# Block 2's attention begins at 1.70 of the block count in place of 1.94

**Trace summary.** The page is one execution under the profiler, slowest core; times in us unless marked ns, Lnnn a source line. Parts: engine busy times, 40 slices in busy tenths (PEclk is TensorE's granted clock), DMA queues, the critical chain, the costliest instruction groups (busy, mean ns, idle before and its releaser), DMA issues.

```text
span 2407.1 us, 49156 instructions; the slowest of 8 cores (2385.4 to 2407.1 us)
## 1 busy us (share of the span) xinstructions
PE 2225.0 (92%) x15318; PEld 995.8 (41%) x15318; DVE 1211.3 (50%) x2307; ACT 1237.7 (51%) x1517; POOL 307.5 (13%) x327
## 2 busy tenths in 40 slices
PE   5869989998999989999999999999999999989996
PEld 2423444444444434444444445444434344344443
DVE  5533547634584446735366353563335642338546
ACT  3123235333555356554676657777667777652012
POOL 3110022100220011100111002110010100011012
PEclk9878899999999999999999999999999999999998
DMA  9999786796467843467434673345853345623584
GB/s 185 174 182 178 251 195 158 163 261 211 116 177 203 276 154 119 131 220 240 129 115 136 224 244 125 111 123 188 263 160 97 121 160 189 189 75 123 190 285 164
DMA packets 143650, 421.60 MB, mean 175 GB/s; under 512 B 15600, under 2 KB 27888, under 8 KB 143088
## 3 DMA queue, kind: packets, MB, share of 16 engines
q1 hardware_dynamic: 130272, 364.98, 47.3%
q0 software_dynamic: 13136, 53.48, 13.7%
HBM read 410.01 MB, written 58.72 MB: 195 GB/s over the span
## 4 chain that ended last, share of the span: by engine, by line
PE 75%; DVE 9%; DMA 8%; issue 5%; ACT 2%; DVEq 0%; SPq 0%; POOL 0%; ACTq 0%; POOLq 0%
PE F L913 28%; PE F L915 17%; PE S L874 10%; PE O L890 9%; PE S L913 3%; DMA w<-wgu 3%; DMA w<-wb 2%; PE F L898 2%; ACT at L795 2%; DMA wb<-w 2%; DVE st L1133 1%; PE F L903 1%; PE F L1022 1%; DVE st L1134 1%; DMA kvd<-h 1%
## 5 line engine op out<-in xcount | busy, mean ns | idle before, releaser
L795 ACT ACTIVATE at<-S 128x1024 bf16<-128x1024 f32 (+3 forms) x1152 | 1033.4, 951 | 730.4 <-PE S L874 729.1
L913 PE MATMUL F<-fq,w 128*128 128x512 bf16 x1864 | 448.6, 388 | 18.7 <-DMA w<-wgu 13.8
L874 PE MATMUL S<-qh,kv 64*128 64x512 bf16 (+1 forms) x2240 | 334.0, 369 | 14.9 <-ACT at L795 10.8
L731 POOL TENSOR_TENSOR rs<-ve,half 128x1 f32<-128x1 f32 x160 | 101.5, 635 | 1465.3 <-DVE ve L1138 1457.7
L890 PE MATMUL O<-at,kv 128*64 128x512 bf16 (+1 forms) x2240 | 278.7, 368 | 10.0 <-DVE at L1268 8.3
L913 PEld LDWEIGHTS F<-fq,w 128*128 128x128 bf16 x1864 | 172.8, 99 | 262.1 <-issue 102.6
L1358 DVE SCALAR_TENSOR_TENSOR sg<-F,sg 128x512 f32<-128x512 f32 x175 | 120.8, 690 | 285.8 <-ACT sg L826 281.1
L915 PE MATMUL F<-fq,w 128*64 128x512 bf16 x1840 | 229.9, 392 | 14.5 <-DMA w<-wgu 13.7
L913 PE MATMUL F<-w,h 128*128 128x512 bf16 x932 | 222.9, 382 | 5.4 <-DMA w<-wb 2.8
L826 ACT ACTIVATE sg<-F 128x512 f32<-128x512 f32 x175 | 104.9, 599 | 176.9 <-PE F L913 126.7
L874 PEld LDWEIGHTS S<-qh,kv 64*128 64x128 bf16 x2240 | 78.4, 94 | 249.1 <-issue 238.4
(11 more groups left out here) (187 smaller groups left out, 2191.0 us busy)
## 6 DMA issues: line engine op xcount, KB each, us to landing
w<-wb SPq DMA_DIRECT2D x400, 512.0 KB, 4.6
kv<-kvd SPq DMA_DIRECT2D x280, 256.0 KB, 3.5
w<-wgu POOLq DMA_DIRECT2D x60, 512.0 KB, 9.4
w<-ad SPq DMA_DIRECT2D x36, 512.0 KB, 4.8
XOUT<-x SPq DMA_DIRECT2D x32, 512.0 KB, 5.3
x<-XIN SPq DMA_DIRECT2D x28, 512.0 KB, 7.1
wb<-w SPq DMA_DIRECT2D x28, 512.0 KB, 7.3
wb<-wd POOLq DMA_DIRECT2D x12, 512.0 KB, 51.0
```

The costliest lines, as they stand in the source:

```text
L731: e.tensor_tensor(out=G.rs[J % JOBS][:], in0=G.ve[J % JOBS][:], in1=G.half[:], op=ALU.pow).then_inc(G.lp, 1)
L795: a.activation(out=G.at[g % ATS][:, :, 0:n], in_=G.S[g % 2][:, :, 0:n], func=AF.Sigmoid, scale=0.5).then_inc(G.sa, 1)
L874: mm = t.matmul(G.S[g % 2][:, h, 0:512 - q0], keys[r, p % 4 * 128:p % 4 * 128 + 128], Q[r, q0:512], start=True, stop=True)
L913: return t.matmul(out, fixed, moving, start=start, stop=stop)
```

**Timings so far.**

| | us |
|---|---|
| median of 3 runs | 2413.93 (2410.7 to 2430.22) |
| the profiled execution | 2408.85 |
| its span on the slowest core | 2407.1 |
| TensorE busy | 2225.0 (92%) |
| ScalarE busy | 1237.7 (51%) |
| VectorE busy | 1211.3 (50%) |
| GpSimd busy | 307.5 (13%) |

**Reference program.**

```python
# layer 0: causal attention with a sigmoid in place of the softmax, 16 heads of 64
h = layernorm(x); Q, K, V = h*sign(bv_q), h*sign(bv_k), h*sign(bv_v)
attn = where(causal, sigmoid(Q @ K.T * SCALE * 4.0), 0)
x = x + attn @ V
# layer 0: gated feed-forward, hidden 3072, int weights / 127
h = layernorm(x); x = x + (silu(h @ wg.T) * (h @ wu.T)) @ wd.T
# layer 1: attention without softmax in a band of 256, then a layer norm
q, k, v = split(layernorm(x) @ W_qkv + b_qkv)
x = x + layernorm((q @ k.T / scale * band_mask) @ v) * ln_w + ln_b
# layer 1: activations rounded to 8 bits, ternary weights 1024 x 1024
h = layernorm(x); x = x + round_clip(h) @ w.T + bias
```

**Patch.**

`AHEAD[b]` is how far ahead of the whole block count the attention of block b + 1 begins. It is 0.06 for all blocks; the change makes it 0.3 for block 2. So the attention of block 1 has the stretch 1.12 to 1.70 in place of 1.12 to 1.94, the attention of block 2 has 1.70 to 2.94 in place of 1.94 to 2.94, and the preparation of block 2 has 1.25 to 1.58 in place of 1.49 to 1.82. No instruction is added or removed; the order changes.

```diff
-AHEAD = (0.06,)*8
+AHEAD = (0.06, 0.3) + (0.06,) * 6
```

**Forecast.** The prediction took TensorE, busy 92% of the span, to bound the kernel. From 2413.9 us it took 6.5 for denser attention, added 5 for token loads and took 4.5 for the hand-over: 2408 us, range 2394 to 2424.

**After the run.** Slower: a run takes 0.74% more time than it did.

The kernel became slower: 2430.02 us in the median against 2413.17 us (16 runs each), a ratio of 1.0074 (95% interval 1.0059 to 1.0089), about 18 us. In some executions of either kernel the cores of one die run at a lower clock and the time is some per cent longer; every ratio here leaves those out. The forecast was 2408 us, range 2394 to 2424.

What follows compares the result with a forecast made beforehand.

Steps and rivals of the forecast that it cites:

- TensorE bounds the kernel: Whole kernel: TensorE busy 92% of the span, same work after; time moves only through its waits and granted clock.
- attention of block 1, put where TensorE starves: Gate/up stage of block 0: 12 more attention steps cost nothing there and are saved later, -6.5 us.
- The granted clock near 0.8: Gate/up stage of block 0, about 95 to 255 us: clock read while TensorE waits 21.5 us for weights.
- the token loads in the full gate/up stage: Block 0's gate/up stage: block 2's 2.1 MB at 181 GB/s is 11.6 us, half counted for slack, about +5 us.
- the sum: Whole kernel: 2413.9 - 6.5 + 5 - 4.5 = 2408 us.
- the first norm of block 1 waits less: Hand-over from block 0 to 1: one or two of four waits, 12.2 us in all, should go, -4.5 us.
- The case that the prediction gave for a slower kernel: Block 0's gate/up stage: loads, chunks, half the stores, 3.9 MB, 21 us less 6.5, 2428 us; slower at 0.04.

**Why the prediction was wrong.**

The main cause of the slower time is that the two stores of block 2's keys and values, 1 MB each, moved with the preparation into block 0's down stage, where TensorE needs a new 512 KB weight tile for each down step. Shown by adding the parts one at a time to the kernel before, with the attention left where it was:

| block 2's parts made early | ratio | 95% interval |
|---|---|---|
| token loads | 1.0010 | 0.9999 to 1.0021 |
| token loads, norm and transposes | 1.0018 | 1.0008 to 1.0028 |
| all of it, the two stores too | 1.0061 | 1.0039 to 1.0083 |
| nothing early, block 1's attention denser | 0.9985 | 0.9972 to 0.9998 |
| the change as made | 1.0074 | 1.0059 to 1.0089 |

The stores are the largest step, 0.43 points or about 10 us (5 to 16 by the two intervals); the down stage alone was 9.8 us longer with them (51.0 against 41.1 us in the mean of the cores), and a weight tile took 10.9 us to land in place of 4.8. The changed kernel shows the same: in and near that stage TensorE waited 11.5 us for weights in the mean of the cores, 4.1 behind the store of the values and 7.4 behind that of the keys, against 2.1 us before.

Point by point:

- That TensorE bounds the kernel, so that the time moves only through its waits and its clock, held: the changed kernel's TensorE does the same work, and was busy for 94 of the 120 us from 240 to 360 us in place of 110.
- That attention of block 1, put where TensorE starves, is free and saves 6.5 us: the mechanism held. With the denser attention alone the kernel was 3.6 us faster (0.15%, interval 0.5 to 6.7 us, so the size isn't refuted), and the gate/up stage of block 0 was as long as before, 132.4 us, with 12 more steps in it. The granted clock near 0.8 that was read for this stage is that of two of the eight cores (0.77 and 0.78 from 110 to 240 us); the others had 0.89 to 0.92.
- That the token loads in the full gate/up stage cost 5 us, half of their share of the bandwidth: alone they cost 2.4 us, with an interval that reaches zero, and with norm and transposes early too 0.18%, 4 us. The changed kernel without their bytes took 1.0052 in place of 1.0074, with overlapping intervals. What the sum left out here is a wait. The loads, issued into full DMA engines, took 43.8 us in the median to land, and VectorE waited 15 us for them in its own order (slowest core):

```profile
DVE st L1133 <- DMA x<-XIN: 15.0, 2, 11.2
```

TensorE in turn waited 7.3 us, in two pieces, for evictions of the gate's results behind it. But with the preparation early and its two stores late VectorE waited 11.8 us for the tokens as well, and that kernel was only 0.18% slower than the kernel before.

- That the first norm of block 1 waits less once its attention ends sooner, saving 4.5 us, failed. The waits that it was read from, four of 12.2 us on one line of a helper, are mostly in other places: one of 5.2 us is at 582 us, far behind this hand-over, and of the other three, 7.1 us between 310 and 365 us, 4.7 are the transposes ahead of the band attention (their outputs go to `kl`). The transposes of the first norm waited 2.4 to 2.5 us before and 2.8 us after, on every core. With only the attention made denser they waited 0.5 to 1.9 us, so about 1 us was there to gain, and in the changed kernel, where block 2's attention follows at once, nothing. In the timeline, before and after, the first line of each pair is the band attention's:

```profile
314.17 1.01 PE L898 MATMUL F<-idb,xnt 128*128 128x128 bf16 x8 [4.40 <-DVE xnt L1144]
...
359.07 0.61 PE L898 MATMUL F<-idb,xnt 128*128 128x128 bf16 x8 [2.40 <-DVE xnt L1144]
```

```profile
349.77 0.96 PE L898 MATMUL F<-idb,xnt 128*128 128x128 bf16 x8 [4.04 <-DVE xnt L1144]
...
390.79 1.01 PE L898 MATMUL F<-idb,xnt 128*128 128x128 bf16 x8 [2.80 <-DVE xnt L1144]
```

- The stores were put at nothing in the sum, and this is the step that failed most: with 10 us for them it comes to 2418 us, slower and not faster. The preparation was costed by what it puts into the stage where it begins, not by what it puts where it ends. The case that the prediction gave for a slower kernel did count half of the stored bytes, in the gate/up stage and at 181 GB/s, and came to 2428 us: near the measured 2430, but by luck, as both stores went out behind that stage, at 272 and 293 us. What they cost is time on the engines: 1 MB took 11.6 and 12.0 us in the down stage, about 87 to 90 GB/s, in packets of under 2 KB, while 512 KB weight tiles land in 4.8 us each, several in flight.
- In the kernel before they were issued at 306 and 316 us, between the down stage and the value products, where few weight loads are due: none of TensorE's waits from 308 to 365 us is for a DMA, on any core. The tail of the preparation stood in the gap between two streaming stages.

The Trainium skill says in "DMA: Bandwidth & Descriptors", "Queues, rings and completion order", that each DMA engine takes the descriptors of a ring in their order. The trace fits this: the weight loads issued on SyncE's queue 0.5 and 1.2 us behind a store came late, and TensorE went on only 12 to 13 us after each store, when the store had landed (12.0 and 11.6 us). Whether the same stores on another queue would have spared the weight loads no run shows.

The parts measured alone add up to 0.61 - 0.15 = 0.46%, the change costs 0.74%. The other 0.28 points (some 7 us) would come only with both together, but the three intervals taken together are about 0.3 points wide to either side, so it may be less or nothing. One part of it shows in the trace: SyncE waits for the stored keys to land before it loads chunks, with down weights behind the wait. It does so for 5.8 to 12.1 us with the preparation alone early too, but there one chunk load follows and TensorE loses 3.6 us behind the store of the keys; with the attention early as well four chunk loads follow and it loses 7.4. With the chunk loads put later these 7.4 us fell to 0.8, the down stage took 57.1 us in place of 60.9, and the kernel 1.0062 in place of 1.0074, some 3 us less with overlapping intervals: likely, and not settled. The rest stays open. Nor was the changed kernel itself run with its stores elsewhere, since its attention needs them then: that they cost 10 us is shown with the attention at its old place, and it includes what SyncE's wait for them costs there.

**What to carry to other kernels.**

When a group of work is moved ahead, follow each of its transfers to the stage where it now lands, the last ones above all, and price them by the time that such a transfer took in the trace, not by bytes at a mean rate. In this case a stage that streams a weight tile per step could bear little beside it on the same queue, and the gap behind it took the same stores without a wait of TensorE for a DMA. Look too at which engine waits for a moved transfer to land, and what that engine issues behind the wait. And where a helper's line gathers waits, look up in the timeline which of its callers waited before a gain is booked on it.

**What was not expected of the hardware.**

- Two 1 MB stores in packets of under 2 KB lowered what the 16 DMA engines moved while they kept them just as busy: 214 and 208 GB/s in windows of 14 and 13 us around them, at a busy share of 1.05 and 0.95, against 289 GB/s at 0.87 in the same place without them.
- 2.1 MB of token loads in a stage with the DMA engines at a share of about 1.0 cost 2.4 us where nothing waited for them soon, though a load put there took 43.8 us to land in the changed kernel, against 8.4 us before. Cut to 32 of their 1024 columns, the loads still took 37 to 41 us to land: what they waited for was not their own bytes.
- The granted clock of the down stage was 0.94 in the mean of the cores (0.90 to 0.97) with the stores in it and TensorE idle for 8.1 of 51.0 us, and 1.00, the 2.4 GHz level, on every core without them and TensorE idle for 1.1 of 41.1 us. The same 306 matmuls kept it busy for 42.9 us in place of 40.1. So of the 9.8 us some 7 are waits and some 3 the lower clock.
